# Where the output bias meets the residual: 32 pieces through scratch, or 12 pieces and five tiles in the projection

## The edit

Pieces 0 to 11 only (tiles 0 to 2) are made ahead, one in each of heads 0 to 11, with one buffer for the piece and one for its 512 bias values. Tiles 3 to 7 are loaded from `xn` itself in the projection, and GpSimd adds the bias rows to each, in its queue between the accumulating stores. The bias rows take the place in H that the second bias had; that one is loaded there after the fifth add.

```diff
             def load_piece(i):
-                if i >= 2:
-                    e.wait_ge(s_xbo[i % 2], 16 * (i // 2))
-                e.dma_start(out=xpiece[i % 2], in_=xn[half(i // 4, 128), half(i % 4, 512)],
-                            ).then_inc(s_xp[i % 2], 16)
+                e.dma_start(out=xpiece[0], in_=xn[half(i // 4, 128), half(i % 4, 512)],
+                            ).then_inc(s_xp, 16)
+                e.dma_start(out=xpiece[1], in_=bor[:, half(i % 4, 512)].to_broadcast([128, 512]),
+                            ).then_inc(s_bq, 16)
...
-            e.dma_start(out=bo_bc[:], in_=bor.to_broadcast([128, 2048]),
-                        ).then_inc(s_bo, 16)
             for r in range(NQ):
                 if r > 0:
                     store_heads(r - 1)
-                if r + 1 in ROUND_OF_PIECE:
-                    load_piece(ROUND_OF_PIECE[r + 1])
-                if r in ROUND_OF_PIECE:
-                    store_piece(ROUND_OF_PIECE[r])
...
-                for i in pieces_of(h):
-                    if i < 31:
-                        load_piece(i + 1)
-                    store_piece(i)
+                if 0 < h < 13:
+                    store_piece(h - 1)
+                if h < 12:
+                    if h > 0:
+                        e.wait_ge(s_xbo, 16 * h)
+                    load_piece(h)
...
-            e.dma_start(out=b2v, in_=b2r.to_broadcast([128, 2048])).then_inc(s_b2, 16)
+            e.dma_start(out=bias_rows, in_=bor.to_broadcast([128, 2048])).then_inc(s_b2, 16)
...
                     e.dma_start(out=xb[s % 3],
-                                in_=xbo_scr[(s + 3) * 128:(s + 4) * 128, :],
+                                in_=xn[(s + 3) * 128:(s + 4) * 128, :],
                                 ).then_inc(s_xb[s % 3], 16)
+            e.wait_ge(g_bo, 5)
+            e.dma_start(out=bias_rows, in_=b2r.to_broadcast([128, 2048])).then_inc(s_b2, 16)
...
+            def add_bias(s):
+                e.wait_ge(s_xb[s % 3], 16 * (s // 3 + 1))
+                e.tensor_tensor(xb[s % 3], xb[s % 3], bias_rows, ALU.add).then_inc(g_bo, 1)
             e.wait_ge(s_b2w, 96)
+            e.wait_ge(s_b2, 16)
             for s in range(6):
                 e.wait_ge(a_x1, s + 1)
                 e.dma_start(out=x1_scr[half(s, 128), :], in_=xb[s % 3], accum_op=ALU.add,
                             max_dma_last_dim=8192).then_inc(s_x1w[s % 3], 16)
+                if s > 0:
+                    add_bias(s + 2)
-            e.wait_ge(s_b2, 16)
+            e.wait_ge(s_b2, 32)
...
-                    if (h, tc) in HEAD_PIECES:
-                        add_bo(HEAD_PIECES[h, tc])
+                    if h < 12 and tc == 14:
+                        add_bo(h)
...
-                v.wait_ge(s_xb[s % 3], 16 * (s // 3 + 1))
+                if s < 3:
+                    v.wait_ge(s_xb[s], 16)
+                else:
+                    v.wait_ge(g_bo, s - 2)
```

More of the change, by code:

```diff
@@ L115, in phys @@
     return (n + 1) % 3
-ROUND_OF_PIECE = {7 + i: i for i in range(14)}
 OTHER_X = dict(zip((2, 3, 4, 5, 7, 8, 9, 10), (12, 13, 14, 15, 8, 9, 10, 11)))
[L122 to L127, removed]
 def jobs(h):
@@ L286, in build @@
         x1bf = [H[:, 40960 + i * 2048:40960 + (i + 1) * 2048] for i in range(2)]
-        b2v = H[:, 28672:32768].bitcast(F32)
+        bias_rows = H[:, 28672:32768].bitcast(F32)
         Hf = H[:].bitcast(F32)
@@ L445, in build @@
         s_bias, s_late = sem("s_bias"), sem("s_late")
-        s_bo = sem("s_bo")
         s_b2 = sem("s_b2")
@@ L454, in build @@
         s_x = s_wo = s_x_wo
-        s_xp = [sem("s_xp0"), sem("s_xp1")]
-        s_xbo = [sem("s_xbo0"), sem("s_xbo1")]
+        s_xp, s_bq, s_xbo = sem("s_xp"), sem("s_bq"), sem("s_xbo")
         s_wu = [sem(f"s_wu{i}") for i in range(3)]
@@ L510, in build @@
         g_root, g_negb = sem("g_root"), sem("g_negb")
-        g_b2 = sem("g_b2")
+        g_b2, g_bo = sem("g_b2"), sem("g_bo")
         def x_t(c, i):
@@ L552, in store_piece @@
                 e.dma_start(out=xbo_scr[half(i // 4, 128), half(i % 4, 512)],
-                            in_=xpiece[i % 2]).then_inc(s_xbo[i % 2], 16)
+                            in_=xpiece[0]).then_inc(s_xbo, 16)
             e.wait_ge(pe_part, 24)
             e.dma_start(out=b1_sb[:], in_=b1b[:]).then_inc(s_late, 16)
-            e.dma_start(out=bo_bc[:], in_=bor.to_broadcast([128, 2048]),
-                        ).then_inc(s_bo, 16)
             for r in range(NQ):
@@ L572, in _ @@
             store_heads(NQ - 1)
-            load_piece(14)
             for h in range(14):
@@ L594, in _ @@
                                 in_=b2r.to_broadcast([128, 2048])).then_inc(s_b2w, 16)
-                for i in pieces_of(h):
-                    if i < 31:
-                        load_piece(i + 1)
-                    store_piece(i)
-            e.wait_ge(s_xbo[0], 256)
-            e.wait_ge(s_xbo[1], 256)
+                if 0 < h < 13:
[4 more added lines that the diff above has]
+                    load_piece(h)
+            e.wait_ge(s_xbo, 192)
             e.wait_ge(pe_v, 48)
@@ L711, in _ @@
                 load(wslab[2 + g], wvc[8 + g], s_wv[g])
-            e.wait_ge(d_xbo, 32)
-            e.wait_ge(s_xbo[0], 256)
-            e.wait_ge(s_xbo[1], 256)
             for g in range(4):
@@ L763, in add_b2 @@
                 e.wait_ge(a_x1, s + 1)
-                e.tensor_tensor(xb[s % 3], xb[s % 3], b2v, ALU.add).then_inc(g_b2, 1)
+                e.tensor_tensor(xb[s % 3], xb[s % 3], bias_rows, ALU.add).then_inc(g_b2, 1)
+            def add_bias(s):
+                e.wait_ge(s_xb[s % 3], 16 * (s // 3 + 1))
+                e.tensor_tensor(xb[s % 3], xb[s % 3], bias_rows, ALU.add).then_inc(g_bo, 1)
             e.wait_ge(s_b2w, 96)
+            e.wait_ge(s_b2, 16)
             for s in range(6):
@@ L1424, in _ @@
                             if (hd, c) == (15, 0):
-                                a.wait_ge(s_xbo[0], 256)
-                                a.wait_ge(s_xbo[1], 256)
+                                a.wait_ge(s_xbo, 192)
                             k_out(hd, c)
@@ L1634, in add_bo @@
             def add_bo(i):
-                v.wait_ge(s_xp[i % 2], 16 * (i // 2 + 1))
-                v.tensor_add(xpiece[i % 2], xpiece[i % 2],
-                             bo_bc[:, half(i % 4, 512)]).then_inc(d_xbo, 1)
+                v.wait_ge(s_xp, 16 * (i + 1))
+                v.wait_ge(s_bq, 16 * (i + 1))
+                v.tensor_add(xpiece[0], xpiece[0], xpiece[1]).then_inc(d_xbo, 1)
             def x_sum(own, m, done=True):
@@ L1756, in _ @@
                     spread_max(0, 8)
[L1757 to L1760, removed]
             q_finish(NQ - 1)
```

## The computation

```python
x = _layernorm(x + attention(x))           # attention ends in: out @ Wo.T + bo
x = _layernorm(x + ffn(x))                 # ffn ends in: h @ proj2.T + proj2_bias
```

## Baseline

| what | value |
|---|---|
| time, median of 3 runs | 1734.12 us |
| profiled execution: its time / span of the slowest core | 1733.89 us / 1732.4 us |
| busy: TensorE, VectorE, ScalarE, GpSimd | 1680.4, 1144.7, 757.6, 117.7 us |
| piece loads `xpieces<-xn`, x32, issue to landing | 5.6 us |
| piece stores `xbo_scr<-xpieces`, x32, issue to landing | 3.9 us |
| tile loads `H<-xbo_scr`, x8, issue to landing | 8.3 us |

### Profiler output for the unedited kernel

How to read it: one execution, slowest core, us unless ns; L and a number is a source line. 1 busy time by engine, 2 the same in 40 slices (tenths; PEclk the granted TensorE clock), 3 DMA queues, 4 the chain that set the end, 5 groups by cost and what they waited for, 6 DMA issues and landing times.

```text
span 1732.4 us, 27292 instructions; the slowest of 8 cores (1723.6 to 1732.4 us)
## 1 busy us (share of the span) xinstructions
PE 1680.4 (97%) x9554; PEld 892.3 (52%) x9554; DVE 1144.7 (66%) x1295; ACT 757.6 (44%) x846; POOL 117.7 (7%) x167
## 2 busy tenths in 40 slices
PE   7999999998899999998999999999999999999997
PEld 3444444443334444443444485766758485766743
DVE  0744574457688888668876785756667575756757
ACT  2054454556678888677234322223231322223124
POOL 2000000100000000011001100000000000000000
PEclk9999999999999999999999999999999999999999
DMA  8988978964444341238485544445454545444454
GB/s 133 173 154 163 180 168 175 188 153 128 107 123 121 98 123 62 62 73 195 100 208 144 133 82 90 88 84 93 80 96 75 97 77 94 82 90 88 85 97 194
DMA packets 62474, 205.97 MB, mean 119 GB/s; under 512 B 9172, under 2 KB 9224, under 8 KB 57864
## 3 DMA queue, kind: packets, MB, share of 16 engines
q0 software_dynamic: 32912, 126.92, 42.8%
q1 hardware_dynamic: 29432, 77.32, 13.5%
HBM read 290.65 MB, written 40.48 MB: 191 GB/s over the span
## 4 chain that ended last, share of the span: by engine, by line
PE 83%; DMA 7%; DVE 3%; ACT 2%; issue 2%; DVEq 2%; POOL 0%; ACTq 0%; SPq 0%; POOLq 0%
PE ps L1161 22%; PE ps L1167 20%; PE ps L861 13%; PE ps L795 7%; PE ps L1140 5%; PE ps L991 5%; PE ps L1056 5%; PE ps L1256 3%; DMA H<-wvc 2%; DMA xpieces<-xn 2%; PE ps L786 2%; DVE X L1781 1%; DMA xbo_scr<-xpieces 1%; DMA W<-wvc 1%; ACT X L1407 1%
## 5 line engine op out<-in xcount | busy, mean ns | idle before, releaser
L1407 ACT ACTIVATE X<-ps,neg_b 128x1024 bf16<-128x1024 f32 x256 | 284.7, 1114 | 106.7 <-PE ps L1056 96.5
L1781 DVE TENSOR_TENSOR X<-X 128x1024 f32<-128x1024 f32 x224 | 274.5, 1225 | 81.0 <-ACT X L1407 67.6
L1482 ACT ACTIVATE ps<-ps 128x512 f32<-128x512 f32 x88 | 51.2, 582 | 300.5 <-PE ps L1167 186.7
L991 PE MATMUL ps<-X,H 128*128 128x512 bf16 x512 | 153.0, 380 | 13.3 <-ACT X L1407 7.9
L1056 PE MATMUL ps<-X 128*128 128x512 bf16 x480 | 143.7, 381 | 0.0
L795 PE MATMUL ps<-W,H 128*128 128x512 bf16 x448 | 135.1, 380 | 4.7 <-ACT X L1375 2.6
L861 PE MATMUL ps<-H,W 128*128 128x512 bf16 x560 | 126.9, 379 | 0.0
L1866 DVE TENSOR_TENSOR ps<-ps,H 128x512 f32<-128x512 f32 x88 | 61.5, 699 | 82.7 <-PE ps L1161 67.0
L1872 DVE TENSOR_TENSOR ps<-ps,H 128x1024 f32<-128x1024 f32 x32 | 39.4, 1232 | 97.6 <-PE ps L1161 97.6
L1476 ACT ACTIVATE H<-ps 128x512 f32<-128x512 f32 x88 | 52.4, 595 | 101.9 <-PE ps L1167 80.4
L1884 DVE TENSOR_TENSOR H<-ps,H 128x1024 f32<-128x1024 f32 x56 | 68.6, 1225 | 37.7 <-PE ps L1167 37.5
(11 more groups left out here) (264 smaller groups left out, 2995.2 us busy)
## 6 DMA issues: line engine op xcount, KB each, us to landing
H<-wu POOLq DMA_DIRECT2D x22, 1024.0 KB, 8.2
W<-wpair POOLq DMA_DIRECT2D x21, 1024.0 KB, 11.8
W<-wu POOLq DMA_DIRECT2D x20, 1024.0 KB, 8.1
b_bc<-wu POOLq DMA_DIRECT2D x20, 1024.0 KB, 8.1
H<-xtc POOLq DMA_DIRECT2D x16, 512.0 KB, 15.3
xpieces<-xn SPq DMA_DIRECT2D x32, 256.0 KB, 5.6
xbo_scr<-xpieces SPq DMA_DIRECT2D x32, 256.0 KB, 3.9
H<-xbo_scr SPq DMA_DIRECT2D x8, 1024.0 KB, 8.3
```

Source lines behind the costliest of these rows:

```text
L991: ins = t.matmul(bank[4 + sc], v_blk(h // 4, tc)[:, half(h % 4, 128)], pbuf[n % 3][:, half(sc, 512)], start=(tc == 0), stop=(tc == 15))
L1407: a.activation(out=pbuf[n % 3], in_=pair[turn(h, tc) % 2], func=AF.Exp, bias=neg_b[:, h:h + 1]).then_inc(a_exp, 1)
L1781: v.tensor_add(acc, acc, pbuf[n % 3]).then_inc(d_acc, 1)
```

## Expected

TensorE was taken to bound the kernel (97% of the span). Terms of -12 us (heads 1 to 3), -1 (head 0 and rounds) and +3 (added adds) gave -10 us: 1724 us, range 1716 to 1733.

## On the chip

Change in run time: +2.3%.

The changed kernel takes 1775.68 us (median of 4 runs, 1767.46 to 1782.90) against 1736.27 us for the kernel before; the ratio is 1.0232 with a 95% interval of 1.0167 to 1.0298. It is slower by about 40 us. Times are medians of all runs, while ratios and their intervals use only the runs in the chip's faster state, since some executions of any of these kernels are longer at a lower granted clock, so a ratio need not be the quotient of the two times.

What follows compares the result with a forecast made beforehand.

Steps and rivals of the forecast that it cites:

- one piece a head, loaded long ahead: Heads: VectorE's adds no longer stand behind late Sync-queue loads, which had cost 12.7 us of waiting in heads 1 to 3.
- Heads 1 to 3 faster by 12 us: Heads 1 to 3: 417 matmuls at 0.211 us need 88 us, 14 less, perhaps 12 as weight loads and head ends stay.
- Another 1 us from head 0 and the projection rounds ahead of it: Head 0 and the projection rounds: these may give 1 us more of gain.
- The added instruction near the head's end: Heads 4 to 11: one added 0.69 us VectorE add each, expected to stall 0.2 to 0.5 us, some 3 us in all.
- Nothing lost in the projection: Projection: GpSimd's 4.5 us add makes tiles 3 to 6 later by 0 to 5 us, but TensorE loses nothing.
- The strongest way to a slower kernel: Projection: GpSimd's adds and accumulating stores delay each other 5 us or more a tile, stalling TensorE 20 us; about 1744 us.

## Review

### Why the prediction was wrong

The prediction was 1724 us, 10 us faster: 12 us from heads 1 to 3, 1 us from elsewhere, less 3 us for an added instruction in each of heads 4 to 11, and nothing for the projection. The change made the kernel 2.3% slower (ratio 1.0232, interval 1.0167 to 1.0298), and the sum missed it by one step.

The step that failed is "one piece a head, loaded long ahead", which counted no wait for the piece. The piece has one buffer. Its load can be issued only when the store of the last piece has landed, and that store is issued behind the denominators' chain of the head, some 7 steps (11 us) before the add. In heads 4 to 9 the Sync queue had also put a 1 MB write (the second bias, to be added to later) directly ahead of that store. On the slowest core the store then landed in 8.1 to 10.8 us instead of 4.2 to 5.2 us, 0.5 to 1.1 us after the write; the load went out late; and VectorE, whose later sums stand behind the add, waited for 45.5 us before it in six heads. This is the main cause. With nothing changed but the write moved behind the load, the ratio fell from 1.0232 to 0.9988 (0.9971 to 1.0005). With the write left in place and a second buffer, which frees the load from that store and lets it go out at the start of the head, it fell to 0.9977 (0.9958 to 0.9995) and no add waited. With the write taken out of the heads and one buffer kept, no add waited either, though the ratio stayed at 0.9996, as the writes then delayed the first exponential of the heads by some 7 us (348.9 against 341.6 us, averages of the cores).

The late issue was only half of the delay. On that core the six stores together took 30 us longer to land than in its heads without the write, and the six loads of the bias values 29 us longer; about 13 us of this was spare time before the add's turn. Four of these loads now went out just behind weight loads of 0.5 MB in GpSimd's queue and took 7.7 to 11.7 us, the other two 4.5 and 6.2 us. On the core that waited least, 13.1 us, the loads went out just ahead of the weight loads and took 3.8 to 6.6 us. No run moved the weight loads, so their share is read from this pattern and not shown apart.

The write stood in the loop before the change too, and the next transfer in the queue came 9.5 us behind it (512.0 against 502.5 us in head 4 of the slowest core of the kernel before), when the write, which took 8.3 us to land there, was done. The prediction read what the pieces wait for and not what their new place in the queue has ahead of it.

45.5 us of waiting became 57.3 us in heads 4 to 10 of the slowest core. TensorE's idle time there rose by 46.2 us (from 4.3 to 50.5 us), and 48.2 us of it now stands before the matmuls of the denominators. The other 11.1 us is the clock: the same work took 185.92 us of busy time in place of 174.81 us, and the granted clock was 0.90 on average, so a part of these heads ran at the lower of its two levels (1.2 GHz in place of 2.4). In the five heads in which TensorE had stood idle for 5.9 to 12.4 us at a time the mean was 0.83 to 0.90, in the other two 1.00.

The other steps:

- Heads 1 to 3 faster by 12 us: right for the core it was read from, too large for most. Core 1, the slowest before, went from 100.9 to 88.0 us, but core 7 from 94.7 to 88.3 us: 13 and 6 us, and 8 us on the average of the eight cores. Part of head 3 stayed, since it waits for weights of the values (3.2 us on core 7).
- Another 1 us from head 0 and the projection rounds ahead of it: head 1 started 0.9 us earlier on the average of the cores (387.9 against 388.8 us), which is far less than the cores differ.
- The added instruction near the head's end, 0.2 to 0.5 us a head: right. Head 11 went from 25.4 to 25.7 us, and with the write out of the heads, heads 5 to 9 took 25.7 us each, where without any piece they took 25.3 to 25.5 us (core 1).
- Nothing lost in the projection, where tiles 3 to 7 now get their bias from GpSimd: right. GpSimd's adds took 4.5 to 6.3 us and delayed VectorE by 4.70 us at the first tile, while TensorE was busy for 90.00 of 90 us on the slowest core. The projection's half of the change alone, with no piece in a head, made the kernel 0.7% faster (ratio 0.9930, 0.9905 to 0.9955).
- The strongest way to a slower kernel was seen in the projection: GpSimd's adds and accumulating stores delaying each other, at 1744 us. The loss was in the heads.

The order of transfers in a queue has a rule to stand beside it. The Trainium skill, in the section "Queues, rings and completion order" of "DMA: Bandwidth & Descriptors", says that each DMA engine consumes the descriptors of a ring in their order, and that a transfer's semaphore is raised only after every earlier write of that engine. The trace agrees: the store of 256 KB was issued 0.7 us behind the write of 1 MB and landed 0.6 us behind it (head 4 of the slowest core of the changed kernel). The runs do not part the two halves of the rule, the order of work and the order of completion.

What stays open: the last 5 to 9 us between these three variants (ratios 0.9977 to 0.9996) and the kernel with no piece in a head (0.9930), once the 2.7 us that the added instructions cost in heads 4 to 11 (205.6 against 202.9 us) are taken off. In each a transfer of the Sync queue that something waits for still lay behind a large one. Moved behind the load, the write delayed the denominators' 4 KB transfers (7.1 us of waiting on one core). With two buffers the loads did (8.6 us on another). Moved to the projection rounds, the writes delayed a store of keys (24.84 us to land). An order without any of these was not tried.

### What to carry to other kernels

When a transfer that something waits for is moved within a queue, list what the queue issues right ahead of it in every pass of the loop, also what only some passes have. Here a store of 256 KB behind a write of 1 MB landed about when the write did. A single buffer makes every load wait for the store before it, so that such a delay passes on to the load, which then also meets other traffic, here the weight loads of another queue; a second buffer, or the large write last in the pass, took the loss away here. A saving read from the slowest core need not be that of the others (13 us against 8 on average here), and the next slowest core sets the time.

### What the runs showed of the hardware

- A 4 KB store took 8.33 us to land behind 0.5 MB of loads that were still on their way in the same queue, issued 4 to 5 us ahead of it, the last of which landed when it did. Here the size said little about when a transfer landed; what was issued ahead of it said more.
- A load of 256 KB took 7.7 to 11.7 us to land when 0.5 to 1 MB of weight loads had gone out 0.9 to 2.4 us ahead of it on another queue, and 4.5 and 6.2 us in the same loop of the same core where there were none.
- The same program lost 13.1 us on one core and 45.5 us on another in the same execution, with the write of 1 MB landing in 6.7 to 9.6 us on the first and in 8.0 to 10.3 us on the second, and the bias load behind it in 3.8 to 6.6 us and 4.5 to 11.7 us. A few microseconds of landing time decided how long a core waited.
